# Hosting the first steps of Local attention in the stages ahead of it

## The diff under test

Six steps of layer 0's run-in (u = 0 to 5) are computed inside mix: PE projects step (u - 3) / 2 after mix step u = 3, 5, ... 13, DVE makes its four products after the bias add of the next even step and its sum after the odd step behind that, and ACT takes one square after each copy. Step 0 of layer 1 is placed likewise at b = 14 and 15 of the feed-forward of layer 0. The cosine and sine tables of layer 0 are scaled at mix step 2 in place of 5. Mix moves to banks 2 to 7, and the hosted steps of layer 0 all use banks 0 and 1. The 16 transfers of S1 are issued by SP in place of ACT, ahead of the feed-forward weights. POOL clears parts of l_kt and l_vs at i = -5 behind a wait for mix, and no longer waits for mix before the loop. Buffers are laid out anew so that T1 and WQ don't lie over what mix uses.

```diff
 class Mix:
-    def tensor(self, pe):
+    def tensor(self, pe, guest):
...
             for s in range(2):
-                ins = pe.e.matmul(ps[:, 4 + u % 2, :], self.woutT[:, s, :], self.GT[:, u % 2, :, 64 * s:64 * s + 64],
+                ins = pe.e.matmul(ps[:, 6 + u % 2, :], self.woutT[:, s, :], self.GT[:, u % 2, :, 64 * s:64 * s + 64],
                                   start=(s == 0), stop=(s == 1))
             ins.then_inc(self.done, 1)
+            guest(u)
+
+    def scalar(self, a, guest):
...
-        a.wait_ge(self.biased, 16)
+            guest(u)
+
+    def sync(self, sp):
+        sp.wait_ge(self.biased, 16)
         for b in range(NB):
-            a.e.dma_start(self.S1D[b], self.S1[:, b, :]).then_inc(self.stored, 16)
+            sp.e.dma_start(self.S1D[b], self.S1[:, b, :]).then_inc(self.stored, 16)
...
 class Local:
+    EARLY = (6, 1)
...
     def gpsimd(self, g, guest):
-        if self.layer == 0:
-            g.e.memset(self.KT[:, :, :, 0:64], 0.0)
-            g.e.memset(self.VS[0:64, :, 0, :], 0.0).then_inc(s["zero"], 1)
         for i in range(-self.AHEAD, n + 3):
+            if self.layer == 0 and i == -5:
+                self.mix.over(g)
+                g.e.memset(self.KT[:, :, :, 0:64], 0.0)
+                g.e.memset(self.VS[0:64, :, 0, :], 0.0).then_inc(s["zero"], 1)
...
     def banks(self, u):
-        return 4 if u % 2 and u < self.AHEAD else 0
+        return 4 if u % 2 and (0 if self.layer else self.early) <= u < self.AHEAD else 0
 
     def project(self, pe, u):
-        bank, old = self.banks(u), u if u >= self.AHEAD else u - 1
+        alone = u >= self.AHEAD or self.layer == 0 and u <= self.early
+        bank, old = self.banks(u), u if alone else u - 1
...
-        if u >= 2 or self.layer:
+        if u or self.layer:
             pe.wait_ge(s["sq"], 2 * (o + old))
             pe.wait_ge(s["swung"], 2 * (o + old))
             pe.wait_ge(s["crossed"], 2 * (o + old))
...
 # tensor program
-            mix.tensor(pe)
+            def ahead_in_mix(u):
+                if u % 2 and 3 <= u < 15:
+                    local[0].project(pe, (u - 3) // 2)
+            mix.tensor(pe, ahead_in_mix)
 
             def next_layer(b):
+                if b == 14:
+                    local[1].project(pe, 0)
                 if b == NB:
-                    local[1].project(pe, 0)
                     local[1].project(pe, 1)
...
 # vector program
-            mix.vector(v, tables(0, 5))
+            def ahead_in_mix(u):
+                if u == 2:
+                    local[0].tables(v)
+                if u % 2 and u >= 5:
+                    local[0].v_sums(v, (u - 5) // 2)
+                if u % 2 == 0 and u >= 4:
+                    local[0].v_turn(v, (u - 4) // 2)
+            mix.vector(v, ahead_in_mix)
+
+            def next_layer(b):
+                if b == 8:
+                    local[1].tables(v)
+                if b == 14:
+                    local[1].v_turn(v, 0)
+                if b == 15:
+                    local[1].v_sums(v, 0)
...
 # scalar program
+            def ahead_in_mix(u):
+                if u >= 4:
+                    local[0].a_square(a, (u - 4) // 2, u % 2)
+            mix.scalar(a, ahead_in_mix)
...
-            ffn[0].scalar(a, lambda b: None)
+            ffn[0].scalar(a, lambda b: local[1].a_square(a, 0, b - 14) if b >= 14 else None)
...
 # gpsimd program
-            mix.over(g)
...
 # sync program
             local[0].fetch(sp)
-            mix.over(sp)
+            mix.sync(sp)
             ffn[0].fetch(sp)
```

More of the change, by code:

```diff
@@ L353, in turn @@
             for t in range(8):
-                ins = pe.e.transpose(ps[:, 2 * k + t // 4, 128 * (t % 4):128 * (t % 4) + 128], gated[:, :, 8 * u + t],
+                ins = pe.e.transpose(ps[:, 2 + 2 * k + t // 4, 128 * (t % 4):128 * (t % 4) + 128], gated[:, :, 8 * u + t],
                                      self.ident)
@@ L364, in tensor @@
             for s in range(2):
-                ins = pe.e.matmul(ps[:, 4 + u % 2, :], self.woutT[:, s, :], self.GT[:, u % 2, :, 64 * s:64 * s + 64],
+                ins = pe.e.matmul(ps[:, 6 + u % 2, :], self.woutT[:, s, :], self.GT[:, u % 2, :, 64 * s:64 * s + 64],
                                   start=(s == 0), stop=(s == 1))
             ins.then_inc(self.done, 1)
-    def scalar(self, a):
+            guest(u)
+    def scalar(self, a, guest):
         for u in range(16):
@@ L374, in scalar @@
             a.e.copy(self.GT[:, k].rearrange("p (a t) x -> p a (t x)", a=2),
-                     self.k.ps[:, 2 * k:2 * k + 2, :]).then_inc(self.copied, 1)
-        a.wait_ge(self.biased, 16)
+                     self.k.ps[:, 2 + 2 * k:4 + 2 * k, :]).then_inc(self.copied, 1)
+            guest(u)
+    def sync(self, sp):
+        sp.wait_ge(self.biased, 16)
         for b in range(NB):
-            a.e.dma_start(self.S1D[b], self.S1[:, b, :]).then_inc(self.stored, 16)
+            sp.e.dma_start(self.S1D[b], self.S1[:, b, :]).then_inc(self.stored, 16)
     def vector(self, v, guest):
@@ L383, in vector @@
             v.wait_ge(self.done, u + 1)
-            v.e.tensor_scalar(S1[:, 8 * u:8 * u + 8], self.k.ps[:, 4 + u % 2, :].rearrange("p (t c b) -> p t c b", t=8, c=NT),
+            v.e.tensor_scalar(S1[:, 8 * u:8 * u + 8], self.k.ps[:, 6 + u % 2, :].rearrange("p (t c b) -> p t c b", t=8, c=NT),
                               self.bout[:, 0:1], None, ALU.add).then_inc(self.biased, 1)
@@ L411, in __init__ @@
         self.vt, self.rs, self.tmp = sb("f_vt", [128, NT]), sb("f_rs", [128, 2, NT]), sb("f_tmp", [128, NT])
-        self.T1, self.T2 = sb("l_t1", [128, self.SLOTS, 1024]), sb("l_t2", [128, 2, 1024])
-        self.SQ = sb("l_sq", [128, 1024])
         self.QT = sb("l_qt", [128, 2, 4, T])
@@ L416, in __init__ @@
         self.VT = sb("l_vt", [128, 2, NT, T])
-        self.WQ, self.WO = sb("l_wq", [128, 1536]), sb("l_wo", [128, 4, 128])
+        sb("l_gap1", [128, 344])
+        self.T2, self.SQ = sb("l_t2", [128, 2, 1024]), sb("l_sq", [128, 1024])
         self.TC, self.TS = sb("l_tc", [128, NT, 2, 64]), sb("l_ts", [128, NT, 2, 64])
         self.QS = sb("l_qs", [128, 2, 64])
-        self.VS = sb("l_vs", [128, 2, NT, T])
         self.ss, self.inv = sb("l_ss", [128, 2, 64]), sb("l_inv", [128, 2, 64])
@@ L423, in __init__ @@
         self.nmx, self.sm, self.rc = (sb(f"l_{n}", [128, 2, self.NW]) for n in ("nmx", "sm", "rc"))
+        self.VS = sb("l_vs", [128, 2, NT, T])
+        self.T1 = sb("l_t1", [128, self.SLOTS, 1024])
+        sb("l_gap2", [128, 1704])
     def attention(self, k, ctx):
@@ L429, in attention @@
         self.OT = sb("l_ot", [128, 2, 4, T])
+        self.WQ, self.WO = sb("l_wq", [128, 1536]), sb("l_wo", [128, 4, 128])
     def feed(self, k, ctx):
@@ L460, in __init__ @@
         self.ins = (trig, qk_in, wqkv_in, wo_in)
+        self.early = self.EARLY[layer]
         self.WQ, self.WO, self.TC, self.TS, self.QS = m.WQ, m.WO, m.TC, m.TS, m.QS
@@ L560, in project @@
             pe.wait_ge(self.fs["hid"], 3 * NB * self.layer)
-        if u == 1 and self.layer == 0:
-            self.mix.over(pe)
-        if u >= 2 or self.layer:
+        if u or self.layer:
             pe.wait_ge(s["sq"], 2 * (o + old))
@@ L580, in tensor @@
                 pe.wait_ge(s["vput"], o + u)
+                if self.layer == 0 and u == 0:
+                    self.mix.over(pe)
                 pe.e.matmul(ps[:, 7, :], R[:, b, c * 128:c * 128 + 128], WQ[:, 1024:1536],
@@ L583, in tensor @@
             u = i + self.AHEAD
-            if (2 if self.layer else 0) <= u < n:
+            if (2 if self.layer else self.early) <= u < n:
                 self.project(pe, u)
@@ L649, in tensor, with a_square @@
             guest(i)
+    def a_square(self, a, u, half):
+        s, o = self.s, self.layer * self.STEPS
+        if half:
+            a.wait_ge(s["crossed"], 2 * (o + u) + 1)
+        else:
+            a.wait_ge(s["qk"], o + u + 1)
+            a.wait_ge(s["sums"], o + u)
+        a.e.activation(self.SQ[:, 512 * half:512 * half + 512], self.k.ps[:, self.banks(u) + half, :],
+                       ACT.Square).then_inc(s["sq"], 1)
     def scalar(self, a, guest):
@@ L671, in scalar @@
             u = i + self.AHEAD
[L672 to L675, removed]
+            if self.early <= u < n:
+                self.a_square(a, u, 0)
             u = i - 2
@@ L681, in scalar @@
             u = i + self.AHEAD
-            if 0 <= u < n:
-                a.wait_ge(s["crossed"], 2 * (o + u) + 1)
-                a.e.activation(self.SQ[:, 512:1024], ps[:, self.banks(u) + 1, :], ACT.Square).then_inc(s["sq"], 1)
+            if self.early <= u < n:
+                self.a_square(a, u, 1)
             if 0 <= i < n:
@@ L709, in tables, with v_swing, v_cross, v_sums @@
         ins.then_inc(s["tabs"], 1)
+    def v_swing(self, v, u, half):
+        s, o = self.s, self.layer * self.STEPS
+        v.wait_ge(s["qk"], o + u + 1)
+        v.wait_ge(s["sq"], 2 * (o + u) + 1 - half)
```

(47 more changed lines are left out.)

## What the kernel has to compute

```python
# _L0_attn_ref: gated convolution, then the output projection ("mix")
cat = jnp.concatenate([gated_a, gated_b], axis=1)
return jnp.einsum('bet,he->bth', cat, w_out) + b_out[None, None, :]

# _L0_ffn_ref: two layers of this
h = shift_token(x)
qkv = h @ wqkv
q, k, v = jnp.split(qkv, 3, axis=-1)
q = l2norm(q) * qs
k = l2norm(k) * ksc
q, k = rotary_xpos(q, k)
o = local_attention(q, k, v)        # windows of 64, this one and the one before
x = x + o.transpose(0, 2, 1, 3).reshape(b, n, INNER) @ wo
h = layernorm(shift_token(x)) * lg + lb
a, g = jnp.split(h @ w1 + b1, 2, axis=-1)
x = x + (a * gelu(g)) @ w2 + b2
```

## Where the time went without the edit

| what | value |
|---|---|
| median of 3 runs | 3019.41 us (3017.31 to 3021.64) |
| the profiled execution: time, span | 3019.95 us, 3018.1 us |
| granted TensorE clock, mean over the span | 0.972 |
| busy: PE, DVE, ACT, POOL | 93%, 74%, 60%, 49% |
| chain that ended last, by engine | PE 78%, DVE 8%, ACT 7%, issue 4%, POOL 3% |
| first mix transpose; last mix bias add begins | 137.28 us; 184.84 us, 1.09 us long |
| mean of one `swing` product, `cross` product, sum of squares (DVE) | 668 ns, 680 ns, 1206 ns |
| POOL's two memsets of l_kt and l_vs | 0.53 us at 186.05 us, 0.94 us at 186.51 us |

### Its profile

One profiled execution on the slowest core, in us unless ns is written; L12 is line 12 of the kernel. 1 busy time (PEld: TensorE's weight loads), 2 busy tenths in 40 slices (PEclk: granted clock), 3 DMA queues, 4 the chain that ended last, 5 costly groups with the idle time before them and its releaser, 6 DMA issues.

```text
span 3018.1 us, 55793 instructions
## 1 busy us (share of the span) xinstructions
PE 2795.6 (93%) x20844; PEld 1517.9 (50%) x20844; DVE 2248.2 (74%) x4504; ACT 1799.1 (60%) x4753; POOL 1478.3 (49%) x1899
## 2 busy tenths in 40 slices
PE   5878999998997999998897999998999999999997
PEld 4745666665443666665443666665233333333332
DVE  6558988984668989985577666654888888888882
ACT  4326776765324767765334666653476767777776
POOL 4039989884228989896221111112244344344332
PEclk9889999999998999999998999999899999999999
DMA  6711111111000111111101111002434334344230
GB/s 156 171 63 26 26 38 26 32 32 26 22 4 16 28 36 26 38 26 33 31 1 42 42 42 43 29 18 77 136 85 115 102 100 117 86 112 114 76 87 16
DMA packets 165821, 173.55 MB, mean 58 GB/s; under 512 B 22123, under 2 KB 153365, under 8 KB 161045
## 3 DMA queue, kind: packets, MB, share of 16 engines
q1 hardware_dynamic: 156958, 162.66, 20.4%
q10 hardware_dynamic: 8592, 7.31, 0.8%
HBM read 85.27 MB, written 55.31 MB: 47 GB/s over the span
## 4 chain that ended last, share of the span: by engine, by line
PE 78%; DVE 8%; ACT 7%; issue 4%; POOL 3%; DMA 1%; ACTq 0%; POOLq 0%; SPq 0%; DVEq 0%
PE ps L1780 8%; PE ps L1770 8%; PE ps L104 7%; PE ps L1714 7%; PE ps L568 6%; PE ps L617 4%; PE ps L603 4%; PE ps L635 4%; PE ps L595 3%; PE ps L581 3%; PE ps L870 3%; PE ps L880 3%; PE ps L889 3%; PE ps L1113 2%; ACT l_pm L658 2%
## 5 line engine op out<-in xcount | busy, mean ns | idle before, releaser
L1963 DVE TENSOR_REDUCE h_mx<-ps 128x1 f32<-128x512 f32 x1024 | 647.9, 682 | 87.4 <-PE ps L1714 86.8
L1897 ACT ACTIVATE h_pt<-ps 128x512 f32<-128x512 f32 x1024 | 548.9, 601 | 203.1 <-PE ps L1770 201.5
L658 ACT ACTIVATE l_pm<-ps,l_nmx 128x128 f32<-128x128 f32 x1024 | 360.6, 378 | 204.8 <-DVE l_nmx L738 204.7
L1714 PE MATMUL ps<-h_ks,h_qs 75*128 75x512 bf16 x1024 | 396.1, 389 | 10.8 <-DVE h_mx L1963 5.1
L1770 PE MATMUL ps<-h_qs,h_ks 75*128 75x512 bf16 x1024 | 387.0, 383 | 2.9 <-ACT h_pt L1897 2.6
L543 POOL TENSOR_TENSOR l_t<-l_t 128x1024 f32<-128x1024 f32 x128 | 302.6, 2364 | 49.4 <-DVE l_t L729 49.3
L507 POOL TENSOR_TENSOR l_pm<-l_pm,l_rc 128x1024 f32<-128x1024 f32 x128 | 243.1, 1899 | 118.0 <-DVE l_rc L755 116.4
L568 PE MATMUL ps<-l_wq,R 128*128 128x512 f32 x512 | 248.9, 611 | 29.2 <-DVE l_t L729 29.1
L1780 PE MATMUL ps<-h_pt,h_va 128*32 128x512 f32 x2048 | 272.5, 604 | 0.0
L536 POOL TENSOR_TENSOR l_t<-l_t,l_inv 128x1024 f32<-128x1024 f32 x128 | 243.7, 1904 | 0.0
L1770 PEld LDWEIGHTS ps<-h_qs,h_ks 75*128 75x128 bf16 x1024 | 98.5, 97 | 283.4 <-ACT h_pt L1897 182.1
(11 more groups left out here) (215 smaller groups left out, 5776.7 us busy)
## 6 DMA issues: line engine op xcount, KB each, us to landing
qk_scratch<-h_part SPq DMA_DIRECT2D x96, 384.0 KB, 3.5
h_qs<-qk_scratch SPq DMA_DIRECT2D x16, 1152.0 KB
h_ks<-qk_scratch SPq DMA_DIRECT2D x16, 1152.0 KB
c_w<-in_taps SPq DMA_DIRECT2D x16, 1024.0 KB, 7.5
l_vs<-l_vt SPq DMA_DIRECT2D x32, 512.0 KB, 5.8
l_vs<-l_vt SPq DMA_DIRECT2D x32, 384.0 KB, 3.7
a_xin<-in_x SPq DMA_DIRECT2D x16, 256.0 KB, 5.7
s_scratch<-m_s ACTq DMA_DIRECT2D x16, 256.0 KB, 4.1
```

Source lines behind the costliest of these rows:

```text
L658: ins = a.e.activation(self.PM[:, k, w8, :], ps[:, 4 + half, 128 * (w8 % 4):128 * (w8 % 4) + 128], ACT.Exp, bias=self.nmx[:, k, w8:w8 + 1] ...
L1714: pe.e.matmul(self.k.ps[:, at % 3, :], self.QS[k][:, h, 128 * qt:128 * qt + 128], self.KS[k][:, h, :], start=True, stop=True).then_inc(sel ...
L1897: a.e.activation(self.PT[:, key % 2, j, n, :], ps[:, 3 + at % 3, :], ACT.Exp, scale=1.0 / math.sqrt(8.0)).then_inc(self.exp, 1)
L1963: v.e.tensor_reduce(self.mx[:, b % 2, u:u + 1], self.k.ps[:, at % 3, :], AX, ALU.max, negate=True).then_inc(self.maxed, 1)
```

## Timing with the edit

The edit saved 0.71% of the run time.

The kernel after takes 2994.03 us (median of 4 runs, 2992.13 to 2997.6), the kernel before in the same comparison 3018.36 us (4 runs, 3013.69 to 3021.64). The ratio is 0.9929, with a 95% interval from 0.9916 to 0.9941, or 18 to 25 us less. The two profiled spans, 3018.1 and 2994.1 us, lie 24.0 us apart.

The account below looks back on a forecast made before the run. PE was taken to pace mix, then ACT's store issue, DVE and later POOL the run-in. From 3019.4 us, 21 us for layer 0 and 1 us for layer 1 give 2997 us, 8 in 10 between 2990 and 3004.

Parts of the forecast that it names:

- ACT's store issue lies on the path: Behind mix, layer 0: sixteen stores hold ACT for 11.44 us before its first square, and every later stage follows in order.
- PE sets mix's pace: In mix: PE's steps come 2.85 us apart; each of six projections adds 1.8 us, five of them 0.9 us of stall.
- The way to the other side: In mix: waits interlock with double buffers, 7.5 us per hosted step, mix 45 us longer, about 3028 us; slower by over 0.2%: 0.03.
- mix ends at 201.3 us: End of mix, layer 0: near 186 us plus 15.3 us of added projections and stalls.
- 15.3 were counted: In mix: lengthening by six hosted steps, 10.8 us of projections on PE and 4.5 us of stall.
- POOL would be done with six additions when mix ends: Behind mix: POOL only clears its tiles (1.5 us), then scales step 1 at about 202.8 in place of 224.16 us.
- the 21 us: Layer 0's run-in: gain from POOL adding step 6 at about 205 in place of 226.02 us.
- nothing behind it gives the shift back: After layer 0's run-in: order stays as before, the 21 us are kept, and stores land long before the first exponentials.
- layer 1 is worth 1 us: Layer 1: DVE's run-in loses a 3.5 us step; feed-forward's PE pays 1.8 us and a wait; 1 us gain.

## Review

### Why the prediction was right

It gave 2997 us, within 2990 to 3004, and the kernel takes 2994.0 us. The main cause of the measured outcome is the run-in of layer 0's attention, the preparation of its first steps behind mix, the convolution's output projection: POOL's addition of step 6, an event in its middle, comes 18.8 us earlier, counted from the first mix transpose, of 24.0 us by which the spans differ. This has two parts that add up. One is the issue of sixteen stores, 11.44 us long, that stood in front of ACT's first square: with that moved to SP and nothing else changed the kernel took 3009.8 us against 3020.4, and POOL's addition of step 6 came 10.2 us earlier. The other is the hosting: with ACT still issuing the stores but six steps hosted, the addition came 8.9 us earlier and the kernel took 3006.5 us, which has layer 1's part and one stretch at the higher clock in it as well.

- That ACT's store issue lies on the path: right. It was told in one breath with the hosting, though, and the prediction put no number on either part. In the changed kernel, too, ACT had nothing to spare: left there, the issue took 12.0 us and POOL sat idle for 9.5 us.
- That PE sets mix's pace, and a projection costs it 1.8 us and a wait of 0.9 us for the four products before it: right. Projections came 8.39 us apart in place of 5.7 for two mix steps. The way to the other side, 7.5 us for each hosted step, didn't come.
- That mix ends at 201.3 us: it ended at 202.3. The last bias add began 16.65 us later, counted from mix, where 15.3 were counted. It stands on DVE behind the four products of step 5, 1.6 us after PE was done with mix, and nothing of that was in the sum.
- That POOL would be done with six additions when mix ends, clear its tiles and scale step 1 at 202.8 us: it scaled it at 205.1. POOL was still adding step 5 when mix ended, and began to clear at 203.74 us. So the 21 us were 19.0.
- That nothing behind it gives the shift back: nearly right. The first row maxima come 18.2 us earlier in the span, 0.8 less than the addition of step 6, and the 487 us behind them are equal to 0.01 us. The last store was issued by 212.3 us and the first exponential began at 235.8, so the stores were in nobody's way.
- That layer 1 is worth 1 us: it was 1.5. The hosted step made feed-forward 2.4 us longer, 1.8 for the projection and 1.2 for the wait for the last normalisation, of which 0.6 was made up behind it, and the run-in 3.9 us shorter. With this step alone not hosted, feed-forward and the run-in were back at 143.67 and 56.71 us.
- What the sum lacked: 4.07 us between the last row maxima of layer 0 and the first gelu. PE has the same work there, but the stretch ran at a granted clock of 0.73 before and 1.00 after. The run-in brought 2 us less than forecast and this stretch 4 us that the forecast did not have, so the total is closer than its terms by luck: without this stretch the kernel would be 19.9 us faster, which still lies in the range, and 22 were forecast.

The arithmetic of the hosting, from the traces: with the stores on SP and nothing hosted, step 6 is added 30.9 us after the last bias add of mix begins, and in the kernel after 5.8 us, which is 25.2 us less; mix is 16.6 us longer. The difference, 8.6 us, is what hosting brings. The 25.2 us can be read as six steps at DVE's 3.5 us and the root that held POOL for 4.1 us between the additions of steps 3 and 4. That reading is argued and not measured apart: the last two of these steps went at POOL's 4.2 us, and against that the end of step 5's addition and the clearing now stand behind mix. A step moved into PE's stage costs mix 2.5 us (the first four) to 3.4 us (the last two). With four hosted in place of six, step 6's addition came only 1.5 us later and the ratio was the same, 0.9929.

That the 4 us in layer 0's last stretch come from the clock is shown: PE's busy time for the same 123 matmuls is 14.13 us before and 10.06 us after, and the other engines' busy times are the same. That they come from the change is not shown: two profiles of the kernel before and two of the kernel after repeat, but with four hosted steps the same stretch at the same time from the start took 18.7 us, and layer 1's took 14.7.

### What to carry to other kernels

Before hosting work in a neighbouring stage, look for instructions that occupy an engine's queue at the seam: here sixteen DMA issues on ACT cost 10.2 us, more than the 8.6 to 8.9 us that six hosted steps gained, and one edit took them off. A guest in a stage that one engine bounds is paid for in large part (here 2.5 to 3.4 us for a step of 3.5 to 4.2), and by the count above about half of the gain is what it hides besides, the root on POOL. So four guests do almost what six do. Sum such a change at the last guest as well as in the steady cycle, since its DVE work stands in front of the host's last result.

### What the runs showed of the hardware

Sixteen store issues of 256 KB held ACT for 11.44 and 12.00 us, and SP for 9.96 to 9.99 us, 0.6 to 0.75 us each, while one landed 3.0 to 3.2 us (by SP) or 4.0 to 4.1 us (by ACT) after its issue. The DMA engines were nearly full in that time, first in the kernel before and then after (the stretch and its length, busy time and count of PE, PEld, DVE, ACT and POOL, granted clock, DMA share, GB/s):

```profile
186.00:197.40 11.40, 2.23 (x6) 0.74 (x4) 1.29 (x2) 0.00 (x0) 1.41 (x2) 0.80 0.96 324
202.35:212.34 9.99, 7.72 (x36) 4.21 (x35) 9.90 (x15) 4.05 (x7) 9.99 (x7) 1.00 0.92 349
```

On SP the first issue took 0.33 us and the median one 0.64. Whether an issue is that long by itself or waits for the DMA engines no run separates. The Trainium skill, in "Perfetto Trace Analysis", section "DMA Optimizations", says that balancing DMAs over the engines that can issue them may help if the bottleneck is descriptor generation, where the issuing engine looks busy as against actual DMA time. These traces don't show that case, with a DMA share of 0.96 and stores that took nearly as long on SP; the 10.2 us came from ACT's squares, which no longer stood behind the issues.

The last stretch of layer 0's attention kept a granted clock of 1.0 or fell to 0.5 (1.2 GHz) with the same work ahead of it. Five-microsecond stretches of the kernel before (PE, PEld, DVE, ACT and POOL busy, clock, DMA share, GB/s):

```profile
740.00:745.00 5.00, 2.60 (x54) 2.14 (x50) 2.34 (x6) 3.38 (x17) 1.74 (x2) 1.00 0.01 3
745.00:750.00 5.00, 3.61 (x40) 3.21 (x40) 1.17 (x2) 1.87 (x2) 0.19 (x1) 0.58 0.00 0
750.00:755.00 5.00, 4.22 (x8) 1.85 (x6) 0.69 (x1) 0.00 (x0) 0.00 (x0) 0.50 0.00 0
```

and of the kernel after, at the same place in the work:

```profile
721.77:726.77 5.00, 2.60 (x54) 2.14 (x49) 2.34 (x6) 3.38 (x17) 1.73 (x2) 1.00 0.01 3
726.77:731.77 5.00, 2.82 (x42) 2.27 (x43) 1.87 (x3) 1.87 (x2) 0.20 (x1) 1.00 0.00 0
731.77:736.77 5.00, 5.00 (x13) 2.06 (x12) 1.38 (x2) 0.84 (x2) 0.00 (x0) 1.00 0.00 0
```

PE had been busy for 2.60 of the first 5.00 us in both. The Trainium skill, in "TensorE: Matmul & The Clock Gate", section "What's actually happening", says that the gate's intervals run freely and don't begin anew with a kernel, so that a transition depends on where the work falls in them. Different levels for equal work at 722 us in two kernels, with six and with four steps hosted, agree with that. That the kernel before and the kernel after each showed its own level in two profiles doesn't speak against it: in the second profile the clock's fall near 40 us and the last row maxima had moved together, both by 0.6 us in the one and by 1.3 and 1.2 us in the other. The cause is not shown.
